# A selective scan with a ternary-weight FFN on eight cores: the head of each core reordered by token tile and channel group

## The chip, the cores and the metric

One Trainium2 chip, eight NeuronCores, one launch. The metric is the device time in microseconds of the slowest core. The kernel before took 266.48 us (median of 3 runs, 266.27 to 266.52).

## The reference, cut to what matters

Four sequences of 1024 tokens with 512 channels go through a Mamba-like selective scan (16 states) and then a two-layer FFN with ternarised weights and quantised activations. Core `2b+h` computes half `h` of sequence `b` (512 tokens, the *own* chunk); to know the state of the scan at its start it also processes the other half (the *lead* chunk, handed over reversed in time).

```python
u = layernorm(x)
x_dbl = einsum('bld,ed->ble', u, W_xproj)            # 64 + 16 + 16 columns
delta = softplus(einsum('blr,dr->bld', x_dbl[..., :64], W_dt) + b_dt)
h[t] = exp(delta[t] * A) * h[t-1] + delta[t] * Bm[t] * u[t]   # per channel and state
y[t] = sum_n h[t, n] * Cm[t, n] + u[t] * D_param
x = x + y
x = x + ffn(layernorm(x))   # bitlinear, gelu, bitlinear with w_hat = sign(round(w / mean|w|)) * mean|w|
```

## The kernel before, in words

Everything is written by hand: each engine has one instruction stream, and semaphores (`wait_ge`, `then_inc`) order them against one another. A core's work has four stages.

**Head** (0 to about 38 us). VectorE (DVE) takes the statistics of the four lead token tiles (`stats`, `aggregate`), POOL the inverse root (`rstd`), DVE normalises (`normalise(LEAD, t)`, L1118). TensorE (PE) transposes u (L928), with one PSUM bank of `y` for each of the 4 channel groups, so that a bank is complete only after the last token tile; ScalarE (ACT) evacuates bank after bank (`evac_ut`, L601); PE projects with four 512-column matmuls (`make_dc`, L835), ACT evacuates the result `dc` (L612), and PE makes the four groups of z (`make_z`, L853). Softplus is max(z,0) + ln(1+exp(-|z|)) plus a correction term: for each channel group g, ACT does `abs_z`, `exp_z` and `log_z` (L621, L625, L633), DVE `one_plus` (L1124), `correction` (L1129 for g = 0, 1; POOL's L463 for g = 2, 3), `positive` (L1137), `add_ln` (L1144), and then the prefix sum of delta (`delta_sums`, L1155). POOL multiplies delta by u (`du`, L474), PE transposes that (`lead_dut`, L863) and ACT evacuates it (L639). DVE also normalises the four own token tiles here (L1118, 128x512 each) and takes the absolute sum of FFN weight piece 0 (`magnitudes`, L1160, 128x2048); ACT takes that of piece 2 (L597).

**Lead steps** (64 steps, i = 0 to 63, to about 105 us). The lead chunk's final state needs no scan: with the prefix sum it is a sum over time. Each step i is one DVE instruction with an accumulator (L1238, or L1235 at the 16 steps of `POOL_STEPS` = 4, 6, 9, 11, 14, 16, 19, 21, 25, 29, ...). It multiplies a decay made by ACT (`decay`, L648, into eight buffers; at the `POOL_STEPS` `decay_direct`, L656, into a single PSUM bank that the step before of this kind must have released) by an input made by PE (`by_diagonal`, L891, three PSUM banks; "fill" f is the f-th of these) or at the `POOL_STEPS` by POOL (`direct`, L496). POOL also builds the diagonals (`diagonal`, L482), each after the last fill that used its buffer. Between the steps the own chunk goes through the same transposes, projection and softplus; at which step a piece of it stands in each engine's stream is a table of numbers, `AT` (`pe_...`, `dve_...`, `act_...`). The absolute sums of weight pieces 1 and 3 stand before steps 0 and 7 on DVE.

**Own scan** (to about 195 us): 72 DVE scans with a product on POOL and a transposing accumulation on PE. **FFN** (to the end): bound by PE.

## Time and profile before

| | us |
|---|---|
| median of 3 runs | 266.48 |
| the profiled execution, its own time | 266.09 |
| its span, slowest core (core 0) | 264.3 |
| spans of all eight cores | 260.6 to 264.3 |
| busy in that span: PE / DVE / ACT / POOL | 230.7 / 222.8 / 193.2 / 170.8 |

The profile is one execution on hardware, read on core 0. The timeline gives start and duration of instructions, in brackets the idle time of the engine before it and what released it; neighbours of the same kind are merged, "x4" being four of them. The windows view gives each engine's busy time in a stretch and the granted TensorE clock (PEclk: 1.00 is 2.4 GHz, 0.50 is 1.2 GHz). Line numbers are those of the kernel before.

### The profile page before, as it was taken

Reading aid. Unit: us, or ns where it says so; the run is one execution under the profiler, and the core shown is the slowest. Engines: PE = TensorE matmul, PEld = TensorE weight load, DVE = VectorE, ACT = ScalarE, POOL = GpSimd, SP = SyncE. Lnnn points to the kernel's source line nnn. Section 1 sums busy time; section 2 is a strip of 40 time slices with the busy share of each in tenths; the row PEclk is TensorE's granted clock in tenths of the full one; section 3 lists DMA queues with packets and bytes.
Section 4 is the critical chain, followed back from the end, with each engine's and each line's share of the span. In section 5 each row is a group of like instructions: output and inputs, shape, how many; then the busy total and the mean of one; then the engine's idle time right before and its main releaser. Section 6 shows DMA issues by size and latency. Waiting matters only on the chain. (4 is left out here: it accounts for less than half of the span.)

```text
span 264.3 us, 4571 instructions; the slowest of 8 cores (260.6 to 264.3 us)
## 1 busy us (share of the span) xinstructions
PE 230.7 (87%) x1584; PEld 180.8 (68%) x1584; DVE 222.8 (84%) x363; ACT 193.2 (73%) x311; POOL 170.8 (65%) x190
## 2 busy tenths in 40 slices
PE   6689679999689949779898898988899998899996
PEld 6438579779689939669777796875754444555575
DVE  2769998868799796699999999999999799879441
ACT  1149377789978979999697988988707899895310
POOL 4233887739959990499989999898387883040100
PEclk9999889999799977999999999999999999999999
DMA  7969500000000039996000000000000000000202
GB/s 164 278 249 330 149 1 2 6 0 4 0 1 2 0 105 300 310 312 247 1 0 2 1 2 0 0 2 1 2 1 0 0 2 1 0 2 0 79 10 72
DMA packets 4672, 17.47 MB, mean 66 GB/s; under 512 B 1237, under 2 KB 1493, under 8 KB 2986
## 3 DMA queue, kind: packets, MB, share of 16 engines
q1 hardware_dynamic: 4650, 17.18, 20.7%
q8 instruction: 13, 0.21, 0.3%
q14 instruction: 9, 0.07, 0.1%
HBM read 16.09 MB, written 1.09 MB: 65 GB/s over the span
## 5 line engine op out<-in xcount | busy, mean ns | idle before, releaser
L539 POOL TENSOR_TENSOR pp<-hh,cb 128x512 f32<-128x512 f32 (+1 forms) x62 | 73.5, 1215 | 18.7 <-DVE hh L1264 17.4
L648 ACT ACTIVATE w<-delta,neg_a 128x512 f32<-128x512 f32 x64 | 45.4, 713 | 9.4 <-DVE hh L1264 9.0
L917 PE MATMUL y<-ident,pp 128*128 128x128 f32 x256 | 42.0, 282 | 10.3 <-POOL pp L539 6.2
L891 PE MATMUL dbu<-dg,dut 128*128 128x128 f32 x320 | 44.0, 291 | 1.9 <-DVE w L1238 1.8
L891 PEld LDWEIGHTS dbu<-dg,dut 128*128 128x128 f32 x320 | 41.9, 207 | 4.4 <-issue 4.4
L1264 DVE TENSOR_TENSOR_SCAN hh<-w,hst,aux 128x512 f32<-128x512 f32 (+1 forms) x40 | 42.8, 1099 | 0.8 <-POOL pp L539 0.5
L917 PEld LDWEIGHTS y<-ident,pp 128*128 128x128 f32 x256 | 27.9, 141 | 20.2 <-POOL pp L539 17.6
L1264 DVE TENSOR_TENSOR_SCAN hh<-w,hst,dbu 128x512 f32<-128x512 f32 (+1 forms) x32 | 36.8, 1189 | 2.9 <-PE dbu L899 2.9
L665 ACT ACTIVATE bs<-dut,bt 128x512 f32<-128x512 f32 x48 | 33.7, 708 | 0.0
L891 PE MATMUL aux<-dg,dut 128*128 128x128 f32 x192 | 27.6, 290 | 6.7 <-POOL dg L482 4.0
L648 ACT ACTIVATE w<-dsum,neg_a 128x512 f32<-128x512 f32 x48 | 31.8, 709 | 0.4 <-DVE dsum L1155 0.4
L891 PEld LDWEIGHTS aux<-dg,dut 128*128 128x128 f32 x192 | 25.3, 204 | 8.3 <-POOL dg L482 4.5
L1004 PE MATMUL y<-w,delta 128*128 128x512 f16 x128 | 29.4, 379 | 1.5 <-DVE delta L1325 1.5
L482 POOL TENSOR_TENSOR dg<-ident,bt 128x512 f32<-128x512 f32 x16 | 18.7, 1168 | 14.2 <-PE dbu L891 9.1
L1238 DVE SCALAR_TENSOR_TENSOR w<-w,dbu 128x512 f32<-128x512 f32 x32 | 21.4, 683 | 6.7 <-PE dbu L891 5.4
L1052 PE MATMUL aux<-w,cb 128*128 128x512 f16 (+1 forms) x128 | 26.8, 353 | 0.0
L1004 PEld LDWEIGHTS y<-w,delta 128*128 128x128 f16 x128 | 12.3, 98 | 15.2 <-DVE delta L1325 2.5
L496 POOL TENSOR_TENSOR pp<-work_lead,hh 128x512 f32<-128x512 f32 x16 | 20.2, 1279 | 0.0
L1052 PEld LDWEIGHTS aux<-w,cb 128*128 128x128 f16 x128 | 12.5, 98 | 9.0
L656 ACT ACTIVATE aux<-dsum,neg_a 128x512 f32<-128x512 f32 x16 | 11.0, 685 | 8.6 <-DVE pp L1235 8.6
L899 PE MATMUL aux<-ident,bs 128*128 128x128 f32 x104 | 16.6, 274 | 0.6 <-DVE hh L1264 0.6
L782 ACT ACTIVATE cb<-y 128x512 f16<-128x512 f32 x12 | 7.0, 592 | 10.9 <-PE y L1035 10.9
(179 smaller groups left out, 424.2 us busy)
## 6 DMA issues: line engine op xcount, KB each, us to landing
cb<-in_w_pieces SPq DMA_DIRECT2D x4, 1024.0 KB, 10.4
cb<-c_dram SPq DMA_DIRECT2D x4, 1024.0 KB, 8.2
xl<-in_x_lead SPq DMA_DIRECT2D x4, 256.0 KB, 4.1
xo<-in_x_own SPq DMA_DIRECT2D x2, 512.0 KB, 9.6
hh<-b_dram SPq DMA_DIRECT2D x1, 1024.0 KB, 7.4
work_lead<-in_w_pieces SPq DMA_DIRECT2D x1, 1024.0 KB, 10.7
dsum<-in_w_pieces SPq DMA_DIRECT2D x1, 1024.0 KB, 13.9
xl<-in_w_pieces SPq DMA_DIRECT2D x1, 1024.0 KB, 16.8
```

The source lines that it names most:

```text
L482: nc.gpsimd.tensor_tensor(dg[:, j % 2], ident[:, :].unsqueeze(1).to_broadcast([P, NT, P]), bt[:, c, :, n:n + 1].to_broadcast([P, NT, P]), ...
L496: nc.gpsimd.tensor_tensor(pp[:, k % 4], work[LEAD][:, a * CH:(a + 1) * CH], b_wide[:, n - DIRECT[0]], ALU.mult).then_inc(direct_done, 1)
L539: nc.gpsimd.tensor_tensor(pp[:, r % 4, lo:hi], hh[:, r % 4, lo:hi], cb[:, n // per, n % per * CH + lo:n % per * CH + hi], ALU.mult).then_i ...
L648: nc.scalar.activation(da[:, g % DA], source, ACT.Exp, scale=neg_a[:, a, n:n + 1]).then_inc(exp_ready, 1)
L665: nc.scalar.activation(bs[:, m % BS, t * D:(t + 1) * D], dut[:, OWN, t], ACT.Copy, scale=bt[:, OWN, t, n:n + 1]).then_inc(bs_ready, 1)
L891: i = nc.tensor.matmul(fill[bank_of(f)][:, t * P:(t + 1) * P], dut[:, c, t, a * P:(a + 1) * P], dg[:, j % 2, t], start=True, stop=True)
L899: i = nc.tensor.transpose(fill[bank_of(f)][:, t * P:(t + 1) * P], bs[:, m % BS, t * D + a * P:t * D + (a + 1) * P], ident[:, :])
L917: i = nc.tensor.matmul(y[:, t, a * P:(a + 1) * P], pp[:, r % 4, t * P:(t + 1) * P], ident[:, :], is_transpose=True, start=False, stop=(s = ...
L1004: m = nc.tensor.matmul(zb[:, k], part[:, i, a * P:(a + 1) * P], w1[:, a, k * 512:(k + 1) * 512], start=(v == 0 and a == 0), stop=(v == 1 a ...
L1052: m = nc.tensor.matmul(acc[:, cols], part[:, i % 2, q * P:(q + 1) * P], w2[:, q, cols], start=(k == 0 and v == 0 and a == 0), stop=(k == H ...
L1238: nc.vector.scalar_tensor_tensor(da[:, i % DA], da[:, i % DA], 1.0, fill[bank_of(k)], ALU.mult, ALU.mult, accum_out=hst[:, s:s + 1]).then_ ...
L1264: nc.vector.tensor_tensor_scan(hh[:, r % 4, lo:hi], da[:, (STEPS + s) % DA, lo:hi], fill[bank_of(fill_of_own[r])][:, lo:hi], hst[:, s:s + ...
```

## The change

The lead transposes of one token tile go to one PSUM bank, and ACT evacuates that bank when its tile is there (`evac_lead_ut`). The lead projection is made in two halves of 256 tokens, the first after two evacuations, in eight matmuls instead of four (`lead_dc`). On ACT, `log_z` of groups 0 and 1 stands between the other groups' `abs_z` and `exp_z`, and the absolute sum of weight piece 2 goes from the head to step 5. On DVE each channel group is carried through `positive`, `add_ln` and `delta_sums` before the next; the four own `normalise` stand before steps 1 and 2 (two each), and the absolute sums of pieces 0, 1 and 3 before steps 8, 12 and 16. POOL's corrections and `du` alternate. PE's own transposes stand at steps 5, 6, 6, 7 instead of 3, 4, 4, 7.

```diff
--- before.py
+++ after.py
-        pe_ut0=3, pe_ut1=4, pe_ut2=4, pe_ut3=7, pe_dc0=9, pe_dc1=10, pe_dc2=10, pe_dc3=12, pe_bt=14, pe_z0=17, pe_z1=19,
+        pe_ut0=5, pe_ut1=6, pe_ut2=6, pe_ut3=7, pe_dc0=9, pe_dc1=10, pe_dc2=10, pe_dc3=12, pe_bt=14, pe_z0=17, pe_z1=19,
...
-        act_lead_dut0=0, act_lead_dut1=0, act_lead_dut2=3, act_lead_dut3=4, act_ut0=8, act_ut1=9, act_dc=14, act_bt=16,
+        act_lead_dut0=0, act_lead_dut1=0, act_lead_dut2=3, act_lead_dut3=4, act_ut0=8, act_ut1=9, dve_own0=1, dve_own1=2, act_dc=14, act_bt=16,
...
-        abs1=0, abs3=7, round0=55, round1=56, round2=58, round3=61, sign1=56, sign0=62, sign2=62, sign3=62,
+        abs0=8, abs1=12, abs2=5, abs3=16, round0=55, round1=56, round2=58, round3=61, sign1=56, sign0=62, sign2=62, sign3=62,
...
-                for g in (2, 3):
-                    correction(LEAD, g)
-                for g in (0, 1):
-                    du(LEAD, g)
+                correction(LEAD, 2)
+                du(LEAD, 0)
+                correction(LEAD, 3)
+                du(LEAD, 1)
...
+                def evac_lead_ut(t):
+                    act.wait_ge(ut_full, t + 1)
+                    nc.scalar.activation(ut[:, LEAD, :, t * P:(t + 1) * P], y[:, t].rearrange("p (a t) -> p a t", a=ND),
+                                         ACT.Copy).then_inc(ut_ready, 1)
+
...
-                for g in range(ND):
-                    evac_ut(LEAD, g)
+                for t in range(NT):
+                    evac_lead_ut(t)
                 evac_dc(LEAD)
                 for g in range(2):
                     abs_z(LEAD, g)
                     exp_z(LEAD, g)
                 evac_bt(LEAD)
-                for g in range(2, ND):
-                    abs_z(LEAD, g)
-                    exp_z(LEAD, g)
+                log_z(LEAD, 0)
+                abs_z(LEAD, 2)
+                exp_z(LEAD, 2)
+                log_z(LEAD, 1)
+                abs_z(LEAD, 3)
+                exp_z(LEAD, 3)
                 act.wait_ge(w_in, 4 * 16)
                 nc.scalar.activation(neg_a[:, :, :], neg_a[:, :, :], ACT.Exp).then_inc(a_ready, 1)
-                for g in range(ND):
-                    log_z(LEAD, g)
-                magnitudes(ABS_BY_ACT[0])
+                log_z(LEAD, 2)
+                log_z(LEAD, 3)
...
-                    for j in ABS_BY_ACT[1:]:
+                    for j in ABS_BY_ACT:
...
-                def make_dc(c, a):
-                    if c == LEAD and a == 0:
-                        pe.wait_ge(wx_in, 16)
-                    pe.wait_ge(ut_ready, a + 1 if c == LEAD else ND + a // 2 + 1)
-                    i = nc.tensor.matmul((fill[3] if c == LEAD else y[:, 0])[0:ONE, :], wx[:, a], ut[:, c, a],
+                def lead_dc():
+                    pe.wait_ge(wx_in, 16)
+                    for h in range(2):
+                        pe.wait_ge(ut_ready, 2 * h + 2)
+                        half = slice(h * HALF_CH, (h + 1) * HALF_CH)
+                        for a in range(ND):
+                            i = nc.tensor.matmul(fill[3][0:ONE, half], wx[:, a], ut[:, LEAD, a, half],
+                                                 start=(a == 0), stop=(a == ND - 1))
+                    i.then_inc(dc_full, 1)
+
+                def own_dc(a):
+                    pe.wait_ge(ut_ready, ND + a // 2 + 1)
+                    i = nc.tensor.matmul(y[0:ONE, 0, :], wx[:, a], ut[:, OWN, a],
...
-                        i = nc.tensor.transpose(y[:, a, t * P:(t + 1) * P], work[LEAD][:, t * D + a * P:t * D + (a + 1) * P], ident[:, :])
-                        if t == NT - 1:
-                            i.then_inc(ut_full, 1)
-                for a in range(ND):
-                    make_dc(LEAD, a)
+                        i = nc.tensor.transpose(y[:, t, a * P:(a + 1) * P], work[LEAD][:, t * D + a * P:t * D + (a + 1) * P], ident[:, :])
+                    i.then_inc(ut_full, 1)
+                lead_dc()
...
-                            make_dc(OWN, q)
+                            own_dc(q)
...
-                for t in range(NT):
-                    normalise(OWN, t)
-                magnitudes(ABS_BY_DVE[0])
...
+                add_ln(LEAD, 0)
+                delta_sums(0)
                 positive(LEAD, 1)
                 one_plus(LEAD, 3)
...
-                for g in (0, 2):
-                    if g == 2:
-                        positive(LEAD, 2)
-                        positive(LEAD, 3)
+                add_ln(LEAD, 1)
+                delta_sums(1)
+                for g in (2, 3):
+                    positive(LEAD, g)
                     add_ln(LEAD, g)
-                    add_ln(LEAD, g + 1)
                     delta_sums(g)
-                    delta_sums(g + 1)

                 for i, ((n, a), pool_turn, k) in enumerate(lead_steps):
-                    for j in ABS_BY_DVE[1:]:
+                    for p in range(PAIRS):
+                        if i == AT[f"dve_own{p}"]:
+                            normalise(OWN, 2 * p)
+                            normalise(OWN, 2 * p + 1)
+                    for j in ABS_BY_DVE:
```

DVE before, from the own normalisation (`xl<-xo`) on (L1160 are absolute sums, L1155 prefix sums):

```order
L1118 TENSOR_SCALAR xl<-xo,mv,rs 128x512 x4
L1160 TENSOR_REDUCE wsum<-cb 128x1
L1124 TENSOR_SCALAR delta<-work_lead 128x512 x2
L1129 TENSOR_TENSOR delta<-work_lead,delta 128x512 x2
L1137 SCALAR_TENSOR_TENSOR delta<-dbu,delta 128x512
L1124 TENSOR_SCALAR delta<-work_lead 128x512
L1137 SCALAR_TENSOR_TENSOR delta<-dbu,delta 128x512
L1124 TENSOR_SCALAR delta<-work_lead 128x512
L1197 TENSOR_SCALAR neg_a<-neg_a 128x64
L1144 TENSOR_TENSOR delta<-delta,pp 128x512 x2
L1155 SCALAR_TENSOR_TENSOR dsum<-y,delta 128x512 x2
```

DVE after the change, from the same place to the second prefix sum and a little on (L1137 is `one_plus`, L1142 `correction`, L1150 `positive`, L1157 `add_ln`, L1168 `delta_sums`):

```order
L1137 TENSOR_SCALAR delta<-work_lead 128x512 x2
L1142 TENSOR_TENSOR delta<-work_lead,delta 128x512 x2
L1150 SCALAR_TENSOR_TENSOR delta<-dbu,delta 128x512
L1137 TENSOR_SCALAR delta<-work_lead 128x512
L1157 TENSOR_TENSOR delta<-delta,pp 128x512
L1168 SCALAR_TENSOR_TENSOR dsum<-y,delta 128x512
L1150 SCALAR_TENSOR_TENSOR delta<-dbu,delta 128x512
L1137 TENSOR_SCALAR delta<-work_lead 128x512
L1209 TENSOR_SCALAR neg_a<-neg_a 128x64
L1157 TENSOR_TENSOR delta<-delta,pp 128x512
L1168 SCALAR_TENSOR_TENSOR dsum<-y,delta 128x512
L1150 SCALAR_TENSOR_TENSOR delta<-aux,delta 128x512
```

The normalisation and the absolute sum have left this stretch, and the prefix sum of group 0 stands ahead of `positive` of group 1.

DVE after the change, from step 0 on (L1252 and L1249 are the steps, L1131 the own `normalise`, L1173 an absolute sum):

```order
L1252 SCALAR_TENSOR_TENSOR w,hst<-w,dbu 128x512
L1131 TENSOR_SCALAR xl<-xo,mv,rs 128x512 x2
L1252 SCALAR_TENSOR_TENSOR w,hst<-w,dbu 128x512
L1131 TENSOR_SCALAR xl<-xo,mv,rs 128x512 x2
L1252 SCALAR_TENSOR_TENSOR w,hst<-w,aux 128x512
L1252 SCALAR_TENSOR_TENSOR w,hst<-w,dbu 128x512
L1249 SCALAR_TENSOR_TENSOR pp,hst<-pp,aux 128x512
L1252 SCALAR_TENSOR_TENSOR w,hst<-w,dbu 128x512
L1249 SCALAR_TENSOR_TENSOR pp,hst<-pp,aux 128x512
L1252 SCALAR_TENSOR_TENSOR w,hst<-w,aux 128x512
L1173 TENSOR_REDUCE wsum<-cb 128x1
```

Two pairs of `normalise` stand before steps 1 and 2, and the absolute sum of piece 0 before step 8; those of pieces 1 and 3 follow before steps 12 and 16.

POOL from the first diagonal on, before (-) and after (+) (L463 `correction`, L474 `du`, L482 `diagonal`):

```order
 L482 TENSOR_TENSOR dg<-ident,bt 128x512
-L463 TENSOR_TENSOR delta<-work_lead,delta 128x512 x2
-L474 TENSOR_TENSOR work_lead<-delta,ut 128x512 x2
+L463 TENSOR_TENSOR delta<-work_lead,delta 128x512
+L474 TENSOR_TENSOR work_lead<-delta,ut 128x512
+L463 TENSOR_TENSOR delta<-work_lead,delta 128x512
+L474 TENSOR_TENSOR work_lead<-delta,ut 128x512
 L482 TENSOR_TENSOR dg<-ident,bt 128x512
 L474 TENSOR_TENSOR work_lead<-delta,ut 128x512 x2
```

The two corrections and the first two products alternate; what follows them is in the same order as before.

## Rows read from the trace of the kernel before

**Rows 1.** Spans and mean granted TensorE clock of two of the eight cores.
```profile
core 0: 264.3 us, clock 0.974
core 1: 260.6 us, clock 0.987
```

**Rows 2.** Busy time in one stretch of core 0: PE, PEld, DVE, ACT, POOL, PEclk, DMA.
```profile
50.00:60.00 10.00, 10.00 (x69) 8.09 (x69) 6.82 (x21) 8.81 (x15) 3.44 (x4) 1.00 0.01 3
```

**Rows 3.** Timeline of core 0, head: start us, duration us, instruction [idle before].
```profile
13.11 3.64 PE L835 MATMUL aux<-ut,wx 128*96 128x512 f32 x8 [0.45 <-ACT ut L601]
...
16.79 0.59 ACT L612 ACTIVATE dc<-aux 96x512 f32<-96x512 f32 x1 [2.36 <-PE aux L835]
...
16.94 1.04 POOL L450 TENSOR_TENSOR skip_dg<-ident,dpar 128x512 f32<-128x512 f32 x1
...
21.75 1.18 DVE L1124 TENSOR_SCALAR delta<-work_lead 128x512 f32<-128x512 f32 x2
```

**Rows 4.** One line's instructions, L835: duration ns min/median/max, first and last start.
```profile
L835 PEld LDWEIGHTS aux<-ut,wx x8: 159/163/164, 13.1 to 15.7; 128*96 128x96 f32 x8
```

**Rows 5.** Timeline of core 0: DVE and POOL from the head to step 1.
```profile
17.00 2.63 DVE L1118 TENSOR_SCALAR xl<-xo,mv,rs 128x512 f32<-128x512 f32 x4 [1.40 <-POOL rs L458]
...
24.65 0.42 DVE L1124 TENSOR_SCALAR delta<-work_lead 128x512 f32<-128x512 f32 x1
...
25.14 1.28 POOL L463 TENSOR_TENSOR delta<-work_lead,delta 128x512 f32<-128x512 f32 x1 [2.84 <-DVE delta L1124]
...
25.58 1.13 DVE L1124 TENSOR_SCALAR delta<-work_lead 128x512 f32<-128x512 f32 x1
...
26.79 1.75 POOL L463 TENSOR_TENSOR delta<-work_lead,delta 128x512 f32<-128x512 f32 x1 [0.36 <-DVE delta L1124]
...
27.34 1.75 DVE L1144 TENSOR_TENSOR delta<-delta,pp 128x512 f32<-128x512 f32 x1
...
35.88 2.26 DVE L1160 TENSOR_REDUCE wsum<-cb 128x1 f32<-128x2048 f32 x1
...
36.04 2.51 POOL L496 TENSOR_TENSOR pp<-work_lead,hh 128x512 f32<-128x512 f32 x2
...
38.06 0.68 DVE L1238 SCALAR_TENSOR_TENSOR w<-w,dbu 128x512 f32<-128x512 f32 x1
...
38.67 0.68 DVE L1238 SCALAR_TENSOR_TENSOR w<-w,dbu 128x512 f32<-128x512 f32 x1
```

**Rows 6.** One line's instructions, L1118: duration ns min/median/max, first and last start.
```profile
L1118 DVE TENSOR_SCALAR xl<-xo,mv,rs x4: 534/538/1254, 17.0 to 19.1; 128x512 f32<-128x512 f32 x4
```

**Rows 7.** Waits of DVE and of ACT, 38 to 56 and to 60 us.
```profile
DVE w L1238 <- PE dbu L891: 2.6, 4, 0.9
ACT aux L656 <- DVE pp L1235: 5.2, 4, 2.8
```

**Rows 8.** Timeline of core 0: step 19 and the chain behind it.
```profile
55.26 0.68 DVE L1235 SCALAR_TENSOR_TENSOR pp<-pp,aux 128x512 f32<-128x512 f32 x1
...
55.99 0.69 ACT L656 ACTIVATE aux<-dsum,neg_a 128x512 f32<-128x512 f32 x1 [0.81 <-DVE pp L1235]
...
59.82 0.69 DVE L1124 TENSOR_SCALAR dut<-xl 128x1024 f32<-128x1024 f32 x1
...
62.62 2.38 POOL L463 TENSOR_TENSOR dut<-xl,dut 128x1024 f32<-128x1024 f32 x1
...
65.03 1.23 DVE L1137 SCALAR_TENSOR_TENSOR delta<-y,dut 128x1024 f32<-128x1024 f32 x1 [0.54 <-POOL dut L463]
...
66.77 1.01 DVE L1124 TENSOR_SCALAR dut<-xl 128x1024 f32<-128x1024 f32 x1
```

**Rows 9.** Busy time in two stretches of core 0 (columns as in Rows 2).
```profile
65.90:68.50 2.60, 0.15 (x2) 0.00 (x1) 2.60 (x7) 2.60 (x6) 1.97 (x3) 1.00 0.00 0
68.60:72.00 3.40, 3.40 (x16) 3.40 (x17) 2.30 (x8) 2.77 (x5) 3.40 (x3) 0.50 0.00 0
```

**Rows 10.** The same of core 1, one stretch.
```profile
68.60:72.00 3.40, 3.40 (x33) 3.40 (x32) 3.27 (x13) 2.76 (x5) 3.40 (x4) 1.00 0.00 0
```

## The prediction

> **What bounds the kernel now.** I read the spans of the cores first. Core 0 is the slowest, 264.3 us; core 1 takes 260.6 at a higher mean clock [rows 1], so part of the spread is TensorE's clock. Then the timeline, because the change touches only what lies ahead of about 60 us; everything behind depends on when those steps are done, and I take it to shift with them.
>
> In the head the path runs through the lead projection. PE is on it from 13.11 to 16.75, ACT evacuates from 16.79, and DVE starts softplus only at 21.75 [rows 3], 1.8 us after the first exponential is there, since the own normalisation from 17.00 [rows 5] and an absolute sum of some 2.2 us stand in front of it. From there DVE works without a gap to step 0 at 38.06 [rows 5].
>
> In the lead steps the bound changes. From 50 to 60 us PE is busy all the time and DVE for only 6.8 of 10 us [rows 2]; between 38 and 56 us DVE waits for PE 2.6 us in four places [rows 7]. From step 19 on a second chain binds: the step at 55.26 frees the single bank, ACT's decay starts at 55.99 [rows 8], and ACT then has no gap up to the own exponential, whose `one_plus` is at 59.82 [rows 8]. **So the change pays only as far as step 19 is done earlier; it is done at 55.95 now.** What DVE gets to do before it is the question.
>
> **A price that decides.** Some DVE instructions and POOL's exclude one another. The own `normalise` takes 0.54 us, but 1.25 the one time that it started with a POOL instruction running (the pair at 16.94 and 17.00) [rows 3, 5, 6]. `one_plus` is 0.42 alone and 1.13 at 25.58, where POOL's correction runs until 26.42 [rows 5]. POOL's next correction takes 1.75 instead of 1.28, behind DVE's `add_ln`, and DVE's next `add_ln`, 1.75 instead of 0.68, behind that [rows 5]: 1.07 us is the price of meeting a full POOL instruction, and the two take turns. The absolute sum (2.26) and two POOL instructions (2.51) ran together at their full speed [rows 5]: a reduction is free of it, and so are the steps and prefix sums, which have an operand in PSUM. The Trainium skill (GPSIMD Engine Reference, section Specifications) says that the SBUF interfaces are shared and that DVE instructions in a 2-port mode or with two SBUF inputs contend; by that rule too, each `normalise` that meets POOL is held, and the trace agrees with 0.72 and 1.07 us. The rule speaks against this change; a sum that priced `normalise` at its own time alone would be 3.0 us lower.
>
> **Part by part**, on core 0.
>
> *Projection.* ACT can evacuate tile by tile while PE transposes the next, so that the first half of the projection starts when PE has issued the last transposes, at about 12.5 instead of 13.11, and the second need not wait. 3.64 us of matmuls [rows 3] stay the same number of columns. I take 0.6 us earlier. Bounds: nothing if the halves cost as much more; 0.65 later if none of the eight additional weight loads of 0.16 us [rows 4] hides (1.3 us against the 0.65). In the trace the loads lie under the matmuls before them: eight records follow in 3.64 us, 0.43 apart. The Trainium skill (TensorE: Matmul & The Clock Gate, section The mechanism) says that a weight load overlaps a matmul in flight only where the row group differs; by it the sum would be 1.3 us higher; this trace disagrees. The input of z is no obstacle: POOL's L450, which waits for the same DMAs, started at 16.94 [rows 3], and z may now start at about 16.9. SP sends its stores 0.6 us earlier; nothing waits for those.
>
> *Softplus and prefix sums.* The stretch of DVE from `one_plus` at 21.75 to the last prefix sum ends at 35.88 [rows 5]: 14.1 us, in which about 2.2 us are holds (0.71 at 25.58, 1.07 at 27.34, some 0.4 at 21.75 [rows 3, 5]), so 11.9 of work. Its order changes, its work does not. It now starts with `one_plus` 0 at 19.3, then waits for the second exponential, and goes on from 20.5 with 11.6 us. Placing POOL's first diagonal, two corrections, four products and the second diagonal beside it, I find four holds, at the first correction, `one_plus` 3, `add_ln` 2 and `add_ln` 3, together 2.3 us. The prefix sums end at 34.4, 1.5 earlier than now. The absolute sum of piece 1 (2.2) has also left: step 0 at 34.4 instead of 38.06, **-3.7 us**. The `log_z` that ACT now does in between are 0.55 us each and ahead of their readers. ACT's absolute sum of piece 2 moves to step 5, where ACT waits for a DVE step anyway (2.8 us is the longest such wait [rows 7]): nothing, and 2 us if that cover were gone.
>
> *Own normalisation before steps 1 and 2.* Four of about 0.45 us each when back to back: +1.8. At that time POOL goes, without waiting, through `du` 3, `direct` 0, `direct` 1, the third diagonal, `direct` 2 and 3, 1.25 us each. The first `normalise` meets the rest of one (0.7), the second a full one (1.07), the third, after step 1, a short rest (0.2), the fourth a full one (1.07): +3.0. Together **+4.8 us**. Bounds: +1.8 if POOL is elsewhere, +6.1 if all four meet a full one.
>
> *Absolute sums.* Three stand between steps 0 and 19 instead of one: **+4.4 us**. They are not held by POOL.
>
> *DVE's waits.* From 38.06 to 55.95 are 17.9 us; 20 steps of 0.61 [rows 5] and one sum of 2.2 are 14.4, so DVE idled 3.5 us. With DVE late and PE free to run its three banks ahead, these go; what remains is some 0.3 us behind the single-bank decays: **-3.2 us**. PE's pieces of the own chunk fit: by the same cadences its fill for step 22 is there 1 us before DVE wants it.
>
> Step 19 is therefore done 3.7 - 4.8 - 4.4 + 3.2 = 2.3 us later. Two things come back behind it. At 65.03 DVE waited 0.54 us for POOL's own correction (62.62 to 65.00) [rows 8], which started late because a diagonal in front of it waited for PE; PE is now relatively earlier: -0.5. And `one_plus` at 66.77 took 1.01 instead of 0.69 beside a POOL instruction [rows 8] that will have passed: -0.3. **Sum: +1.5 us.** That is 266.09 + 1.5 for the profiled execution; the median of the runs is 0.4 above it, so 266.48 + 1.5 = 268.0.
>
> **Rivals.**
>
> *No holds at the normalisations.* If POOL's products fall beside the steps and not beside the `normalise` (its own chain depends on the same prefix sums, and it too is held), the term is +1.8 instead of +4.8 and the time 265.0, faster. It decides from 1.5 us of holds downwards. Against it: at step 0 POOL has six instructions before it that need nothing from DVE but the last `add_ln`. Chance 0.20.
>
> *The clock.* Behind the second `one_plus` PE now sits idle from 65.9 to 68.5 and is granted half speed, 1.2 GHz, from 68.6 to 72 [rows 9]; core 1 worked more in front of it and kept 2.4 GHz [rows 10], and it is also a faster core [rows 1]. DVE waits about 1.6 us for PE there. With 0.8 us less of idle time PE may keep its clock: -1.6, 266.4, no change. Chance 0.22.
>
> *The reverse.* Steps 0 to 2 now stretch over 6 us while PE has only its three banks to fill: if it is granted half speed from there, the own transposes and the fill for step 7, some 2.2 us of PE work, take twice that, and 1.3 us of it reaches DVE: 269.3. Chance 0.14.
>
> *The halves don't shorten the projection* (the change doesn't do what it says): +0.65 to +1.3, 268.7 to 269.3. Chance 0.07.
>
> **Numbers.** The forecast, all holds and neither clock event, has 0.37. The range goes from the first rival, 264.9, to the half-speed one with some more, 269.9. A difference of 0.2% (0.5 us) is about what can be told from none. Faster: 0.20 and a part of the clock case, 0.30. Same: most of the clock case, 0.13. Slower: the rest, 0.57.
>
> **What would show it.** The first `one_plus` at 19.3; step 0 near 34.4; own `normalise` with durations of 1.2 to 1.6 us before steps 1 and 2; DVE's wait for PE between steps 3 and 19 almost gone; step 19 done near 58.3 and the own `one_plus` near 62.2; PEclk at 1.00 or 0.50 in the 4 us behind the gap before step 34. I am wrong if step 0 is not 3 us earlier (head), if the `normalise` take 0.5 us (holds), or if DVE still idles over 1 us before step 19.

## The result, and the profile after

The changed kernel takes 267.02 us (median of 20 runs) against 266.09 for the kernel before on the same chips (20 runs): ratio 1.0038, 95% interval 1.0019 to 1.0056, slower by 0.4%. The forecast was 268.0 in a range of 264.9 to 269.9. Two of the 20 runs of the kernel before and one of the changed one fell in a slower state of the chip (273 to 281 us), in which the cores of a die show a lower clock, and the ratios leave such runs out. The profiled execution took 266.63 us, its spans by core are

```profile
core 0: 264.8 us, clock 0.981
core 1: 262.9 us, clock 0.987
core 2: 264.6 us, clock 0.981
...
core 6: 262.9 us, clock 0.994
core 7: 264.1 us, clock 0.981
```

against 264.3 for core 0 and 260.6 for core 1 before [rows 1]. I read both traces by milestones: the start of DVE's steps 0, 19 and 50 and of the first own scan. The stretches from step 19 to step 50 and from there to the first own scan turn out to be the same on every core but for the granted clock, so they say more than the totals.

| core 0, us | before | after | difference |
|---|---|---|---|
| step 0 | 38.06 | 34.66 | -3.4 |
| step 19 | 55.26 | 57.96 | +2.7 |
| first own `one_plus` (second chain) | 59.82 | 62.52 | +2.7 |
| step 50 | 85.76 | 87.36 | +1.6 |
| first own scan | 107.82 | 108.28 | +0.5 |
| span | 264.3 | 264.8 | +0.5 |

**The head**, timeline of the changed kernel, core 0 (start us, duration us, instruction, in brackets the idle time before it and its releaser):

```profile
12.46 3.29 PEld L844 LDWEIGHTS aux<-ut,wx 128*96 128x96 f32 x16
12.56 3.62 PE L844 MATMUL aux<-ut,wx 128*96 128x256 f32 x16
...
16.22 0.59 ACT L617 ACTIVATE dc<-aux 96x512 f32<-96x512 f32 x1 [2.83 <-PE aux L844]
...
19.49 0.43 DVE L1137 TENSOR_SCALAR delta<-work_lead 128x512 f32<-128x512 f32 x1 [4.37 <-ACT work_lead L630]
20.53 0.43 DVE L1137 TENSOR_SCALAR delta<-work_lead 128x512 f32<-128x512 f32 x1 [0.61 <-ACT work_lead L630]
...
33.52 1.22 DVE L1168 TENSOR_TENSOR_SCAN dsum<-y,delta 128x512 f32<-128x512 f32 x1
34.66 0.66 DVE L1252 SCALAR_TENSOR_TENSOR w<-w,dbu 128x512 f32<-128x512 f32 x1
```

The sixteen records of 256 columns take 3.62 us, as eight of 512 took 3.64 [rows 3]; the weight loads lie beside them. `dc` is evacuated 0.57 us earlier. DVE is idle for 4.37 us before the first `one_plus`: the own normalisation and the absolute sum that stood there are gone, and nothing has taken the place.

**Steps 0 to 3**, DVE and then POOL, core 0 (L1131 is the own `normalise`):

```profile
35.24 2.52 DVE L1131 TENSOR_SCALAR xl<-xo,mv,rs 128x512 f32<-128x512 f32 x2
37.69 0.67 DVE L1252 SCALAR_TENSOR_TENSOR w<-w,dbu 128x512 f32<-128x512 f32 x1
...
38.30 2.32 DVE L1131 TENSOR_SCALAR xl<-xo,mv,rs 128x512 f32<-128x512 f32 x2
40.54 0.68 DVE L1252 SCALAR_TENSOR_TENSOR w<-w,aux 128x512 f32<-128x512 f32 x1
...
34.79 2.69 POOL L496 TENSOR_TENSOR pp<-work_lead,hh 128x512 f32<-128x512 f32 x2
37.88 1.05 POOL L482 TENSOR_TENSOR dg<-ident,bt 128x512 f32<-128x512 f32 x1 [0.40 <-PE dbu L906]
38.89 2.87 POOL L496 TENSOR_TENSOR pp<-work_lead,hh 128x512 f32<-128x512 f32 x2
```

The two pairs take 2.52 and 2.32 us where they overlap POOL's products (4.7 us of DVE, from each pair's start to the step behind it), and PE waits behind them: its own transposes start when the last `normalise` is done.

```profile
40.68 1.53 PE L835 MATMUL y<-ident,xl 128*128 128x128 f32 x12 [1.03 <-DVE xl L1131]
```

DVE's waits for PE between steps 3 and 19, four in [rows 7], have gone; two of 0.15 us for ACT remain.

**The own chunk's chain and the clock.** Timeline of PE, core 0, and busy time in three stretches (PE, PEld, DVE, ACT, POOL, PEclk, DMA):

```profile
64.21 3.58 PE L906 MATMUL dbu<-dg,dut 128*128 128x128 f32 x16 [1.27 <-DVE w L1252]
```

```profile
71.69 1.13 PE L906 MATMUL aux<-dg,dut 128*128 128x128 f32 x8 [1.15 <-DVE w L1252]
```

```profile
62.90:64.20 1.30, 0.04 (x1) 0.02 (x1) 1.30 (x4) 1.30 (x3) 0.67 (x2) 1.00 0.00 0
64.30:67.70 3.40, 3.40 (x17) 3.40 (x18) 2.29 (x8) 3.40 (x6) 1.61 (x1) 0.51 0.00 0
71.70:75.10 3.40, 3.40 (x30) 3.40 (x31) 3.27 (x11) 2.93 (x5) 3.40 (x3) 1.00 0.02 5
```

The second own `one_plus` starts at 70.25 now, and the gap of PE behind it, 2.48 us before, is 1.15 us; behind that gap PE has 2.4 GHz (1.00 from 71.7 on, where it had 0.50 before [rows 9]). But it has 1.2 GHz one gap earlier, from about 64.3 to 67.7, after a wait of 1.27 us: sixteen matmuls take 3.58 us there. Core 5 runs the same program, waits as long at that place and has PEclk 1.00 behind it:

```profile
63.72 2.02 PE L906 MATMUL dbu<-dg,dut 128*128 128x128 f32 x16 [1.28 <-DVE w L1252]
```

```profile
64.30:67.70 3.40, 3.40 (x32) 3.40 (x32) 3.40 (x9) 3.40 (x6) 2.92 (x3) 1.00 0.01 2
```

It issues 32 matmuls where core 0 issues 17. The eight cores give the price: from step 19 to step 50 the cores 1, 5, 6 and 7 take 27.99 to 28.00 us, the cores 0, 2, 3 and 4, with the half-speed stretch, 29.39 to 29.47. In the kernel before, cores 1 and 5 take 28.94 and 28.95, the other six 30.3 to 30.5. So the half-speed stretch costs 1.4 to 1.6 us in either kernel, and **at equal clock the change makes this part 0.95 us shorter**.

**A second stretch of half speed.** Before step 60 PE waits 3.96 us for POOL's diagonal in both kernels. The row of the kernel before, and its clock behind it:

```profile
97.21 2.08 PE L891 MATMUL aux<-dg,dut 128*128 128x128 f32 x8 [3.96 <-POOL dg L482]
```

```profile
97.20:104.00 6.80, 6.79 (x37) 6.79 (x38) 5.04 (x13) 6.80 (x12) 1.91 (x1) 0.59 0.96 302
```

The same of the changed kernel:

```profile
98.81 2.07 PE L906 MATMUL aux<-dg,dut 128*128 128x128 f32 x8 [3.96 <-POOL dg L482]
```

```profile
98.80:102.20 3.40, 3.39 (x17) 3.39 (x18) 2.18 (x8) 3.40 (x6) 1.91 (x1) 0.54 0.90 323
102.20:105.60 3.40, 3.40 (x33) 3.40 (x32) 3.12 (x7) 3.40 (x7) 0.00 (x0) 1.00 0.98 340
```

Core 0 had half speed for most of 6.8 us before, and for most of 3.4 now. From step 50 to the first own scan it took 22.06 us and takes 20.92. Both kernels have cores with the long form and with the short one (21.9 to 22.3 us on five cores and 20.8 to 21.0 on three before; 22.1 and 22.4 on two and 20.8 to 21.1 on six after). Whether the change favours the short one, one profile of each can't say; over all runs, where only a mean clock for each core is known, the cores had 0.980 in the kernel before (46 of its runs beside the experiments) and 0.985 in the changed one (19 of its 20 runs), so it spends less time at half speed on the whole. On core 0 it is what lies between +1.6 at step 50 and +0.5 in the end.

### The profile page after: what moved, and what is told of

Read it like the earlier page. It is cut to its first block and busy times, and to the rows that moved or that the text cites. A ratio compares the mean times of both kernels' runs of the same rounds, so it can differ in the third digit from the quotient of the medians.

```text
span 264.8 us, 4587 instructions; the slowest of 8 cores (262.9 to 264.8 us)
## 1 busy us (share of the span) xinstructions
PE 230.4 (87%) x1592; PEld 181.2 (68%) x1592; DVE 224.3 (85%) x363; ACT 192.9 (73%) x311; POOL 171.1 (65%) x190
## 3 DMA queue, kind: packets, MB, share of 16 engines
q1 hardware_dynamic: 4650, 17.18, 20.8%
## 5 line engine op out<-in xcount | busy, mean ns | idle before, releaser
L670 ACT ACTIVATE bs<-dut,bt 128x512 f32<-128x512 f32 x48 | 33.8, 710 | 0.0
L906 PE MATMUL aux<-dg,dut 128*128 128x128 f32 x192 | 27.0, 285 | 5.8 <-POOL dg L482 4.6
L906 PEld LDWEIGHTS aux<-dg,dut 128*128 128x128 f32 x192 | 24.5, 199 | 7.8 <-POOL dg L482 4.7
L482 POOL TENSOR_TENSOR dg<-ident,bt 128x512 f32<-128x512 f32 x16 | 18.8, 1178 | 15.4 <-PE dbu L906 10.3
L1252 DVE SCALAR_TENSOR_TENSOR w<-w,dbu 128x512 f32<-128x512 f32 x32 | 21.3, 680 | 3.5 <-PE dbu L906 2.3
L496 POOL TENSOR_TENSOR pp<-work_lead,hh 128x512 f32<-128x512 f32 x16 | 20.8, 1311 | 0.8 <-DVE pp L1249 0.8
```

The source lines that it names most:

```text
L482: nc.gpsimd.tensor_tensor(dg[:, j % 2], ident[:, :].unsqueeze(1).to_broadcast([P, NT, P]), bt[:, c, :, n:n + 1].to_broadcast([P, NT, P]), ...
L496: nc.gpsimd.tensor_tensor(pp[:, k % 4], work[LEAD][:, a * CH:(a + 1) * CH], b_wide[:, n - DIRECT[0]], ALU.mult).then_inc(direct_done, 1)
L670: nc.scalar.activation(bs[:, m % BS, t * D:(t + 1) * D], dut[:, OWN, t], ACT.Copy, scale=bt[:, OWN, t, n:n + 1]).then_inc(bs_ready, 1)
L906: i = nc.tensor.matmul(fill[bank_of(f)][:, t * P:(t + 1) * P], dut[:, c, t, a * P:(a + 1) * P], dg[:, j % 2, t], start=True, stop=True)
L1252: nc.vector.scalar_tensor_tensor(da[:, i % DA], da[:, i % DA], 1.0, fill[bank_of(k)], ALU.mult, ALU.mult, accum_out=hst[:, s:s + 1]).then_ ...
```

## The experiments

The kernels were timed in three groups, each beside the kernel before, and the ratio is to that one. Its median was 266.25 us beside the first four, 266.48 beside the next four and 265.72 beside the last three. Milestones are of core 0, in us:

| kernel | median | ratio, 95% interval | step 0 | step 19 | step 50 | first own scan |
|---|---|---|---|---|---|---|
| before | 266.09 | | 38.06 | 55.26 | 85.76 | 107.82 |
| after | 267.02 | 1.0038, 1.0019 to 1.0056 | 34.66 | 57.96 | 87.36 | 108.28 |
| norm_head | 263.58 | 0.9901, 0.9882 to 0.9919 | 33.13 | 53.20 | 82.46 | 103.54 |
| norm_late | 272.47 | 1.0216, 1.0191 to 1.0242 | 34.36 | 61.37 | 89.92 | 110.99 |
| full_dc | 268.08 | 1.0073, 1.0048 to 1.0098 | 35.24 | 59.60 | 87.58 | 108.64 |
| abs0_head | 266.82 | 1.0025, 1.0008 to 1.0041 | 34.44 | 57.34 | 85.54 | 107.74 |
| pool_waits | 264.18 | 0.9919, 0.9896 to 0.9941 | 33.92 | 54.78 | 82.80 | 103.90 |
| abs0_act | 263.52 | 0.9891, 0.9866 to 0.9915 | 33.97 | 53.57 | 83.44 | 104.25 |
| warm_late | 261.90 | 0.9836, 0.9796 to 0.9877 | 34.09 | 54.15 | 82.14 | 101.70 |
| old_softplus | 266.57 | 1.0017, 0.9993 to 1.0041 | 34.03 | 57.10 | 85.06 | 107.44 |
| own_late_only | 268.41 | 1.0102, 1.0085 to 1.0119 | 36.70 | 56.74 | 87.26 | 109.66 |
| warm_only | 263.74 | 0.9934, 0.9915 to 0.9954 | 37.55 | 54.75 | 85.25 | 104.81 |
| warm_after | 264.43 | 0.9951, 0.9935 to 0.9967 | 34.33 | 58.63 | 86.61 | 106.18 |

Step 0 differs by up to 1.5 us between the cores of one execution of one program, so below I compare stretches between milestones where I can.

### norm_head: the own normalisation back in the head

```diff
@@ DVE, ahead of softplus @@
+                for t in range(NT):
+                    normalise(OWN, t)
@@ DVE, lead steps @@
-                    for p in range(PAIRS):
-                        if i == AT[f"dve_own{p}"]:
-                            normalise(OWN, 2 * p)
-                            normalise(OWN, 2 * p + 1)
```

> The changed kernel with one thing different: the four own normalisations stand in the head again, behind the own statistics, where DVE of the changed kernel idles 4.4 us. Theory (four normalisations held by POOL cost 4.8 us on a DVE that binds up to step 19): they run from about 16.5 to 18.9 us and cost nothing there; step 0 stays near 34.7; step 19, 57.96 in the changed kernel, comes 4.3 to 4.8 us earlier, near 53.4; the own one_plus near 58; time about 3 to 4 us below the changed kernel, some 263.5. Rival (PE binds the lead steps as in the kernel before, so DVE work in them is free): step 19 not before 55, time within 0.5 us of the kernel before.

263.58 us, 3.4 below the changed kernel (3.6 by the ratios) and 1% below the one before: the theory held. DVE in the head of this kernel:

```profile
16.71 2.62 DVE L1131 TENSOR_SCALAR xl<-xo,mv,rs 128x512 f32<-128x512 f32 x4 [1.40 <-POOL rs L458]
19.26 0.75 DVE L1137 TENSOR_SCALAR delta<-work_lead 128x512 f32<-128x512 f32 x2
```

The four `normalise` end by 19.3, when the first exponential is there anyway (19.49 in the changed kernel): in the head they cost nothing. What had kept `one_plus` at 21.75 before [rows 3] was the absolute sum behind them. Step 0 to step 19 takes 20.07 us on six of eight cores instead of 23.06: 3.0 us of the 4.7 that they occupied DVE come back, since DVE now waits for PE and ACT three times instead (0.60, 0.28 and 0.51 us before steps 2, 3 and 5).

### pool_waits: the normalisations stay, POOL stands aside

```diff
@@ POOL, direct(), its first product @@
+                        pool.wait_ge(u_ready, NT + NT)
```

> The changed kernel with one wait more: POOL's first product for a step waits until the four own normalisations before steps 1 and 2 are done, so that POOL is silent beside them. Theory (the hold by POOL is 3.0 of their 4.8 us): the two pairs take 0.9 to 1.1 us each instead of 2.5 and 2.3, step 2 starts about 2.9 us earlier (40.54 in the changed kernel), step 4 no later than 39.5 with its product just made, and step 19 2.5 to 3 us earlier, near 55.3; time about 2.5 us below the changed kernel. Rival (the pairs are long for another reason, their scalar operands or the place between accumulating steps): the pairs keep 2.3 to 2.5 us, and POOL being later makes the kernel slower.

This is the test of the price: the same instructions at the same places on DVE, but POOL's products start when the last `normalise` is done. DVE, then POOL:

```profile
34.51 1.00 DVE L1132 TENSOR_SCALAR xl<-xo,mv,rs 128x512 f32<-128x512 f32 x2
35.43 0.68 DVE L1253 SCALAR_TENSOR_TENSOR w<-w,dbu 128x512 f32<-128x512 f32 x1
...
36.03 1.00 DVE L1132 TENSOR_SCALAR xl<-xo,mv,rs 128x512 f32<-128x512 f32 x2
...
38.56 0.69 DVE L1250 SCALAR_TENSOR_TENSOR pp<-pp,aux 128x512 f32<-128x512 f32 x1 [0.32 <-POOL pp L497]
...
37.16 2.53 POOL L497 TENSOR_TENSOR pp<-work_lead,hh 128x512 f32<-128x512 f32 x2 [3.06 <-DVE xl L1132]
```

Each pair takes 1.00 us instead of 2.52 and 2.32, so the holds were 1.52 and 1.32, **2.8 us together**. POOL idles 3.06 us, and the first step that reads a product waits 0.32 us for it. Step 0 to step 19 takes 20.85 us on all eight cores, 2.2 to 2.5 less than in the changed kernel. The kernel takes 264.18 us: a wait added, 2.8 us less than the changed kernel (3.2 by the ratios). That the time fell by just the size of the holds is in part chance, for this profiled execution also has no half-speed stretch between step 19 and step 50 (28.0 us on all eight cores). But the 2.2 to 2.5 us are free of that, and they show that the normalisations were expensive by what ran beside them and not by their own work.

### own_late_only: the kernel before with this part alone

```diff
-        pe_ut0=3, pe_ut1=4, pe_ut2=4, pe_ut3=7,
+        pe_ut0=5, pe_ut1=6, pe_ut2=6, pe_ut3=7,
@@ DVE, head @@
-                for t in range(NT):
-                    normalise(OWN, t)
@@ DVE, lead steps @@
+                    for p in range(PAIRS):
+                        if i == p + 1:
+                            normalise(OWN, 2 * p)
+                            normalise(OWN, 2 * p + 1)
```

> The kernel before with one part of the change alone: the four own `normalise` leave the head of DVE and stand before steps 1 and 2 (PE's own transposes at steps 5, 6, 6, 7). Theory (POOL holds them): each pair lasts 2.3 to 2.6 us instead of 1.0; the head is 1.6 to 2 us shorter, step 0 at 36.1 to 36.5 instead of 38.06 on core 0; the stretch from step 0 to step 19, 17.2 us now, becomes 19 to 20 us, since 4.8 us are added and up to 3 us of waits for PE go; step 19 starts at 55.5 to 56.2 instead of 55.26; time 266.3 to 267.2. Rival (in this order POOL's instructions fall elsewhere and hold nothing): pairs of 1.0 to 1.3 us, the stretch 17.2 to 17.8, step 19 at 53.5 to 54.2, time 264.7 to 265.3.

268.41 us, 1% slower than before and above what I expected. Step 0 is at 36.70 and step 0 to step 19 takes 20.04 us, in the theory's range, but the holds were not what it said:

```profile
37.30 1.00 DVE L1118 TENSOR_SCALAR xl<-xo,mv,rs 128x512 f32<-128x512 f32 x2
...
38.82 2.71 DVE L1118 TENSOR_SCALAR xl<-xo,mv,rs 128x512 f32<-128x512 f32 x2
...
38.80 1.05 POOL L482 TENSOR_TENSOR dg<-ident,bt 128x512 f32<-128x512 f32 x1 [1.62 <-PE dbu L891]
```

POOL was waiting for PE from 37.2 to 38.8, and the pair that fell there was not held; the second was, by 1.71 us. So neither the theory (both pairs held) nor the rival (none) fits: in this order one pair is. The loss all the same is larger than the change's own, because little in this kernel pays for it: the head shrank by 1.4 us on core 0 and by 0.5 in the mean of the cores. The slowest core, 6 (267.2 us), lost 1.1 us more between steps 8 and 12, with a granted clock of 0.66 and 0.50 from 42 to 46.

### norm_late: the normalisations before step 7

```diff
-        pe_ut0=5, pe_ut1=6, pe_ut2=6, pe_ut3=7, pe_dc0=9, pe_dc1=10, pe_dc2=10, pe_dc3=12,
+        pe_ut0=7, pe_ut1=8, pe_ut2=8, pe_ut3=9, pe_dc0=10, pe_dc1=12, pe_dc2=12, pe_dc3=13,
-        act_ut0=8, act_ut1=9, dve_own0=1, dve_own1=2,
+        act_ut0=9, act_ut1=10, dve_own0=7, dve_own1=7,
```

> The changed kernel with all four own normalisations before step 7, where POOL idled from 43.8 to 46.9 us in the changed kernel, and PE's and ACT's pieces of the own chunk one to two steps later so that nothing waits. Theory (the price is the hold by POOL): they take 1.8 to 2.2 us instead of 4.8, step 19 about 2.8 us earlier, near 55.2, time near 265. Rival (what costs is that they stand between steps at all, or their own length is 1.2 us there): they take 4 us or more together, step 19 not before 57.

272.47 us, and it answers neither theory, because the place was badly chosen. The four `normalise` still met POOL (its products run from 38.62 to 42.5 there), and PE had nothing to do until they were done. DVE, then PE:

```profile
40.60 3.13 DVE L1131 TENSOR_SCALAR xl<-xo,mv,rs 128x512 f32<-128x512 f32 x4
...
43.78 0.86 PE L835 MATMUL y<-ident,xl 128*128 128x128 f32 x4 [4.53 <-DVE xl L1131]
```

4.53 us of idle PE, half speed behind them (a granted clock of 0.57 from 44 to 48), and PE's pieces of the own chunk then late for every step up to 19. What it did show: the own `normalise` gates PE too. Where it stands counts on both engines.

### abs0_head and abs0_act: what an absolute sum costs

```diff
@@ abs0_head, DVE, ahead of softplus (taken out of the steps) @@
+                magnitudes(ABS_BY_DVE[0])
@@ abs0_act, from norm_head: ACT takes piece 0, behind its last log_z @@
-    ABS_BY_DVE = (0, 1, 3)
+    ABS_BY_DVE = (1, 3)
...
+                magnitudes(0)
...
-                    for j in ABS_BY_ACT:
+                    for j in ABS_BY_ACT[1:]:
```

> The changed kernel with the absolute sum of weight piece 0 in DVE's idle time of the head instead of before step 8. Theory (DVE binds up to step 19): it costs nothing in the head if the piece has landed by 17 us, at most 0.5 us if it lands near 17.5; step 19 1.7 to 2.2 us earlier, near 56; time about 1.5 to 2 us below the changed kernel, near 265.2. Rival (absolute sums between the steps are covered by waits for PE): step 19 unchanged within 0.5 us.

> norm_head with the absolute sum of weight piece 0 on ACT in the head, behind the last logarithm, where ACT idles 3 us, instead of on DVE before step 8. Theory (DVE binds steps 4 to 19 there too, PE 1 us behind it): step 19, 53.2 in norm_head, comes 1 to 1.6 us earlier until PE's stream binds, the own one_plus as well; time 262.0 to 262.7. Rival (PE already binds): step 19 within 0.3 us, time 263.5.

In abs0_head the sum fills the 4.37 us gap of the head: it runs from 17.82 (its piece of the weights lands only then) and the first `one_plus` is at 20.03 instead of 19.49. A sum of 2.2 us has left the steps, but step 0 to step 19 takes 23.0 us instead of 23.2 in the mean of the eight cores (22.9 and 23.3 on core 0; without the two cores that have a half-speed stretch in it, 22.65 to 22.94 against 23.05 to 23.35), and the time moved by 0.2 us. The theory (2 us) fell. DVE waits for others as soon as it has less to do:

```profile
45.14 0.69 DVE L1253 SCALAR_TENSOR_TENSOR w<-w,dbu 128x512 f32<-128x512 f32 x1 [0.82 <-ACT w L653]
46.63 0.69 DVE L1250 SCALAR_TENSOR_TENSOR pp<-pp,aux 128x512 f32<-128x512 f32 x1 [0.80 <-ACT aux L661]
```

abs0_act says the same from the other side: the stretch is 19.7 us against 20.1 in norm_head (mean of the cores), and the time 263.52 against 263.58. From step 0 to 19 DVE leads PE and ACT so narrowly that 2.2 us off DVE alone buy 0.2 to 0.4.

### full_dc and old_softplus: the two parts of the head

```diff
@@ full_dc: the projection undivided, after the last evacuation @@
-                    for h in range(2):
-                        pe.wait_ge(ut_ready, 2 * h + 2)
-                        half = slice(h * HALF_CH, (h + 1) * HALF_CH)
+                    for h in range(1):
+                        pe.wait_ge(ut_ready, NT)
+                        half = slice(0, CH)
@@ old_softplus: DVE, ACT and POOL in the order of the kernel before; DVE's part @@
-                add_ln(LEAD, 0)
-                delta_sums(0)
...
-                for g in (2, 3):
-                    positive(LEAD, g)
+                for g in (0, 2):
+                    if g == 2:
+                        positive(LEAD, 2)
+                        positive(LEAD, 3)
                     add_ln(LEAD, g)
+                    add_ln(LEAD, g + 1)
                     delta_sums(g)
+                    delta_sums(g + 1)
```

> The changed kernel with the lead projection undivided: four matmuls of 512 columns after all four evacuations. Theory: the projection starts about 0.8 us later and ends about 0.7 us later; every milestone up to step 19 moves by that much (step 0 near 35.3, step 19 near 58.6); time 0.6 us more than the changed kernel. Rival (the halves pay for their additional weight loads): no difference or a gain.

> The changed kernel with the order of the lead softplus of the kernel before on DVE, ACT and POOL (prefix sums in pairs, corrections before the products); the rest of the change stays. Theory (DVE's 11.6 us of work there stay the same, and the holds of about 2.3 us too): step 0 within 0.5 us of 34.66; the milestones behind it the same; time within 0.5 us of the changed kernel. Rival (the order by group is what brought step 0 forward): step 0 1 us or more later.

full_dc: the eight matmuls start at 13.11 and `dc` is evacuated at 16.79, both to the hundredth what they were before [rows 3], and step 0 is at 35.24 instead of 34.66. The halves are worth 0.6 us there and 0.9 in the mean of the cores (35.05 against 34.10); by the ratios the kernel is 0.9 us slower than the changed one (0.35%). Cores 0 and 4 of its profiled execution also take 24.4 us from step 0 to step 19 where the six others take 23.05 to 23.35; that kind of difference is a stretch of half speed, shown further down for another kernel.

old_softplus: step 0 at 33.8 to 34.4 on the eight cores, where the changed kernel has 33.5 to 34.7; the mean is 34.10 in both. The order by channel group, the part of the diff with the most lines, moves nothing. Its ratio is 0.2% below the changed kernel's, with intervals that overlap.

### warm_late, warm_only, warm_after: what the half speed before the own scan costs

```diff
@@ PE, lead steps, ahead of the fill of step 60 @@
+                    if i == 60:
+                        pe.wait_ge(dut_ready, ND + 1)
+                        keep_warm(y[:, 0], 34)
```

The edit on norm_head, on the kernel before and on the changed one: 34 transposes into a bank that is free at that time, in the wait for POOL. They add work and change no output.

> norm_head with 34 idle transposes on PE in its wait of 4 us before the fill of step 60 (their bank is free then). Theory (that wait costs PE its clock and the last lead fills and the skip product then run at 1.2 GHz): PEclk stays at 1.00 there; the first own scan comes 0.8 to 1.5 us earlier relative to step 50; time 262.1 to 262.9. Rival (what bounds that stretch is DVE's and ACT's sign work): the clock stays up and the time is that of norm_head, 263.6.

> The kernel before with 34 transposes into a free bank ahead of the fill of step 60, where PE waits 4 us for POOL. Theory (the granted clock after that wait is what costs): on every core the stretch from step 50 to the first own scan becomes 19.6 us instead of 20.8 to 22.3, PEclk 1.00 in it; nothing changes before step 60; time 266.3 - 1.2 to 2.5 = 263.8 to 265.1, the slowest core (0) having 22.06 now. Rival (the gain seen in warm_late belongs to its earlier start and not to the transposes): the stretch stays at 20.8 to 22.3, time 266.0 to 266.8.

> The changed kernel with the same 34 transposes. Theory: the stretch from step 50 to the first own scan becomes 19.6 us on every core instead of 20.8 to 22.4; on core 0 it had 20.9, so the time goes from 267.0 to 265.6 (265.2 to 265.9), and the distance to warm_only is larger than the one between the two kernels without them, by about the 1.1 us by which core 0 of the change already had the shorter half-speed stretch. Rival: the change's own loss is mended by the transposes as well, and both kernels come out within 0.5 us of one another.

PE in warm_late, core 0, and the stretch behind:

```profile
89.47 3.88 PE L291 MATMUL y<-ident 128*128 128x128 f32 x34
93.63 1.16 PE L906 MATMUL aux<-dg,dut 128*128 128x128 f32 x8 [0.29 <-POOL dg L482]
```

```profile
93.60:100.40 6.80, 6.77 (x59) 6.76 (x60) 5.85 (x16) 6.80 (x12) 1.93 (x1) 1.00 0.97 245
```

The eight matmuls behind the wait take 1.16 us instead of 2.07, the granted clock is 1.00 instead of 0.59, and from step 50 to the first own scan all 24 cores of the three kernels take 19.53 to 19.57 us, instead of 20.8 to 22.4. The theory held: that stretch of half speed costs 1.2 to 2.8 us by core, in every kernel here. The Trainium skill (TensorE: Matmul & The Clock Gate, What's actually happening) says that "the default state is throttled, and activity releases the throttle"; these three runs agree, since transposes with no use to anyone make the next 59 matmuls run at 2.4 GHz.

It pays 2.0 us in warm_only (265.72 to 263.74), 1.7 in warm_late (against norm_head, by the ratios) and 2.3 in warm_after (1.0038 to 0.9951). The two kernels with the transposes are 0.7 us apart, the two without 0.9. My expectation that they would differ by 1.1 us more did not hold; nor is 0.7 within the rival's 0.5. One reason is in the trace: core 0 of warm_only has a further half-speed stretch in the own scan (0.66 and 0.50 granted from 108 to 116), and from its first own scan to its end it takes 158.0 us where core 3 takes 156.5.

warm_late is the best version, 261.90 us, 1.6% under the kernel before (0.9796 to 0.9877, a wide interval: two of its six runs took 264.4 and 264.5 us, each with core 7 more than 2 us longer than the others): the halves of the projection, the own normalisation in the head, the absolute sums in the steps, and the transposes.

## Where the prediction was right, and where it was not

**The head.** Step 0 at 34.66 for a forecast of 34.4; `dc` 0.57 us earlier for 0.6; first `one_plus` at 19.49 for 19.3. What shortened the head is the work that left it and the halves. The four holds stood where the prediction put them (the first correction 1.54 us instead of 0.68, `one_plus` 3 0.90 instead of 0.42, the last two `add_ln` 0.95 and 0.74 instead of 0.68), but are 1.7 us together and not 2.3; small waits between the instructions took the rest. So the term for softplus was right to 0.3 us and its parts less so, and old_softplus shows that the new order is worth nothing by itself.

**The holds.** 4.8 us forecast for the own normalisations before steps 1 and 2; they hold up DVE for 4.7. The two pairs last 4.84 us by the timeline and 2.00 with POOL standing aside, so the hold of 3.0 was 2.8. This decided the sign: without it the kernel takes 264.2 (the rival "no holds" had 265.0). That holds on the equal stretches too: 2.2 to 2.5 us off 267.0 leave 264.5 to 264.8, less than 266.1. By the Trainium skill (GPSIMD Engine Reference, Specifications) DVE instructions in a 2-port mode contend with GpSimd for the SBUF interfaces; the pairs with 1.00 and 2.52 us, the same instruction with POOL idle and with POOL working, agree. The absolute sums beside POOL took 2.28 and were not held, as before.

**The waits of DVE and step 19.** Forecast 2.3 us later, measured 2.7. From step 0 to step 19 the forecast is 6.0 us more, the trace has 6.1. The sum holds, but one term of it can't be read as a price: **"Absolute sums: +4.4"** is what they occupy on DVE, and taking one out gives 0.2 to 0.4 us back (abs0_head, abs0_act), because DVE's waits, booked in their own term as -3.2, return. The same is true of the normalisations: 4.7 us of DVE, 3.0 of time (norm_head). The terms hold as a sum and mislead one by one.

**Behind step 19.** The forecast had -0.8, from a `positive` that no longer waits for POOL and a `one_plus` that no longer meets it. At equal clock it is -0.95 (28.95 to 28.00). On core 1, which has no half-speed stretch there in either kernel, the two own `one_plus` start 6.33 us apart instead of 6.95, and the second takes 0.69 us instead of 1.01. `positive` between them no longer waits for POOL. The forecast missed that the first `one_plus` is held now: 0.93 us instead of 0.69 [rows 8].

**The clock: the step that failed.** The forecast left the clock as it was and had a rival in which PE keeps 2.4 GHz behind the second `one_plus`, worth 1.6 us. PE does keep it there. Its reason is not borne out, though, and the reading behind it was wrong: the prediction says that core 1 worked more in front of the gap, but it compared the cores at the same time and not at the same place of the program. Core 1 of the kernel before waits as long as core 0 (2.48 us), and keeps 2.4 GHz:

```profile
67.63 1.13 PE L891 MATMUL aux<-dg,dut 128*128 128x128 f32 x8 [2.49 <-DVE w L1238]
```

So the length of the gap alone does not decide between the two clocks behind it, and no run here shows what does. The rival also looked at one gap; on four of the eight cores, core 0 among them, the half speed comes after the gap before, the one behind the first `one_plus`, and costs 1.4 us. In the profiled executions the half speed went from six cores to four and from one gap to the other, and the metric takes the slowest core, so that the four cores without it did not lower the time. The second miss is the stretch before the own scan, which I took to shift unchanged: on core 0 it is 1.1 us shorter in this execution. This is the difference between the forecast (268.0) and the result (267.0) as far as the profiled executions show: the sum of the prediction is +1.5 at step 50 (measured +1.6) and -1.1 comes behind it. That the two figures at step 50 agree to 0.1 us is in part luck: the head gave 3.4 instead of 3.7, and step 19 to step 50 gave 1.1 instead of 0.8. Whether the medians differ from the forecast for the same reason can't be read from one profile each.

**The reverse rival** (half speed in the steps behind step 0, 1.3 us) did not happen in the profiled execution of the changed kernel, but it is real: in warm_after, which is the same program up to step 60, cores 0, 5 and 6 have it. Core 0 and then core 1 of warm_after:

```profile
40.00:44.00 4.00, 3.61 (x18) 3.62 (x19) 3.46 (x11) 1.81 (x3) 2.75 (x3) 0.57 0.02 4
```

```profile
40.00:44.00 4.00, 3.66 (x33) 3.47 (x32) 3.85 (x13) 2.35 (x4) 2.21 (x2) 1.00 0.00 0
```

From step 0 to step 19 the three cores take 24.3 us, the others 23.0 to 23.3; the kernel before takes 17.2 on all eight. Four of the changed kernel's 20 runs took 268.8 to 269.1 us, and none of the kernel before lies there; this stretch would explain them. In each, one core (in one run two) is about 2 us or more longer than the rest at a mean clock of 0.968 or 0.974. But none of the four was profiled, so that it is this stretch is argued and not shown.

**The halves.** They shorten the projection as forecast, by 0.6 us, and the eight additional weight loads cost nothing that can be seen (3.62 us for the projection, 3.64 before); the rival by which they don't is out.

## What to carry to other kernels

Price a moved instruction by two questions and not by its duration: what covered it where it stood (here an idle gap of the head, which made it free), and what runs beside it where it goes (here GpSimd products, which made 2.0 us into 4.8). If the new place has a neighbour that excludes it, making the neighbour wait can give most of it back (264.2 us with the wait, 263.6 in the old place). And a gap of TensorE that gets shorter is no safe gain until the gaps before and behind it have been read on every core: here the half clock showed up behind the one before.

## What the runs showed of the hardware that I had not expected

- VectorE's `tensor_scalar` of 128x512 f32 from SBUF to SBUF takes 0.50 us in the mean of a pair with GpSimd idle and 1.16 to 1.26 us with GpSimd's `tensor_tensor` going on; the waiting is mutual but not even: over the two pairs VectorE lost 2.8 us and GpSimd 0.5 (2.69 and 2.87 us instead of 2.51 to 2.53).
- The same program on eight cores of one execution shows the half clock on four of them and not on the others, at the same place. Behind waits of TensorE of 1.27 and of 2.48 us it went either way; behind the one of 3.96 us all the cores lost time, between 1.2 and 2.8 us.
- Thirty-four idle transposes of 0.11 us, in a wait that was there anyway, gave 2.0 us (0.7%), where the best reordering, norm_head, gave 2.6.
